# Decoder layer on eight cores: the logarithm's correction for the second half of the channels on VectorE instead of GpSimd

**Trace summary.** How to read it: one execution, slowest core, us unless ns; L and a number is a source line. 1 busy time by engine, 2 the same in 40 slices (tenths; PEclk the granted TensorE clock), 3 DMA queues, 4 the chain that set the end, 5 groups by cost and what they waited for, 6 DMA issues and landing times.

```text
span 244.4 us, 2725 instructions; the slowest of 8 cores (240.4 to 244.4 us)
## 1 busy us (share of the span) xinstructions
PE 202.7 (83%) x922; PEld 138.1 (57%) x922; DVE 202.5 (83%) x213; ACT 134.5 (55%) x264; POOL 141.0 (58%) x57
## 2 busy tenths in 40 slices
PE   7798989389685799949969999984398979899980
PEld 7322534255473756745665774754385679767630
DVE  0195799999999999999999999999994458666654
ACT  2375954752793552853664574375442787299320
POOL 1001695569969996999999999999400112000002
PEclk9999689958999555785875555795557799999997
DMA  6997593010130012021025000040005999700002
GB/s 150 293 262 252 77 299 142 19 69 0 43 43 22 23 43 43 0 43 46 1 80 178 21 27 0 0 151 20 0 0 157 268 322 347 284 0 4 0 1 86
DMA packets 6270, 23.33 MB, mean 95 GB/s; under 512 B 848, under 2 KB 1232, under 8 KB 4464
## 3 DMA queue, kind: packets, MB, share of 16 engines
q1 hardware_dynamic: 5504, 19.88, 27.5%
q10 hardware_dynamic: 752, 3.28, 4.4%
HBM read 22.60 MB, written 0.56 MB: 95 GB/s over the span
## 4 chain that ended last, share of the span: by engine, by line
PE 30%; POOL 25%; issue 20%; DVE 15%; ACT 5%; DMA 3%; POOLq 0%; DVEq 0%; ACTq 0%
POOL b_x L346 21%; PE bank L1085 6%; PE bank L1097 5%; PE bank L1106 5%; DVE h L695 4%; DVE h L632 4%; PE bank L1038 3%; DMA ctx_delta<-inT_dram 3%; POOL rs L352 2%; PE bank L946 2%; PE bank L996 2%; PE bank L978 2%; POOL nm L354 2%; DVE b_x L654 1%; DVE ctx_delta L660 1%
## 5 line engine op out<-in xcount | busy, mean ns | idle before, releaser
L346 POOL TENSOR_TENSOR b_x<-u,b_row 128x1024 f32<-128x1024 f32 x30 | 116.1, 3905 | 12.2 <-DVE h L695 7.0
L695 DVE TENSOR_TENSOR_SCAN h<-d_a,b_x 128x1024 f32<-128x1024 f32 x32 | 101.6, 3214 | 0.5 <-ACT d_a L466 0.5
L1106 PE MATMUL bank<-ones 128*128 128x128 f32 x164 | 27.6, 320 | 21.3 <-DVE acc L706 20.0
L466 ACT ACTIVATE d_a<-ctx_delta,a_neg 128x511 f32<-128x511 f32 x64 | 41.1, 728 | 4.3 <-issue 3.5
L1106 PEld LDWEIGHTS bank<-ones 128*128 128x128 f32 x164 | 24.4, 224 | 30.4 <-DVE acc L706 24.9
L474 ACT ACTIVATE probs<-bank,neg_max 128x128 f32<-128x128 f32 x64 | 18.3, 371 | 38.6 <-DVE neg_max L713 38.6
L1050 PE MATMUL bank<-ident,h 128*128 128x128 f32 x128 | 25.0, 361 | 0.0
L706 DVE SCALAR_TENSOR_TENSOR acc<-bank,c_cols,acc 128x512 f32<-128x512 f32 x32 | 22.3, 736 | 3.1 <-PE bank L1050 3.1
L996 PE MATMUL bank<-xT_k,qT 32*128 32x256 f32 x64 | 24.6, 518 | 0.0
L1019 PEld LDWEIGHTS bank<-v_aug,pT 128*128 128x128 f32 x128 | 22.4, 264 | 0.2 <-issue 0.2
L1050 PEld LDWEIGHTS bank<-ident,h 128*128 128x128 f32 x128 | 22.5, 195 | 0.0
(11 more groups left out here) (136 smaller groups left out, 286.6 us busy)
## 6 DMA issues: line engine op xcount, KB each, us to landing
w_raw<-w_dram SPq DMA_DIRECT2D x5, 1024.0 KB, 10.2
b_row<-b_scratch SPq DMA_DIRECT2D x16, 256.0 KB, 3.4
w_raw<-w_dram ACTq DMA_DIRECT2D x2, 1024.0 KB, 5.6
ctx_delta<-w_dram SPq DMA_DIRECT2D x2, 1024.0 KB, 10.4
u<-w_dram SPq DMA_DIRECT2D x2, 1024.0 KB, 11.8
xT_k<-xT_dram SPq DMA_DIRECT2D x1, 1024.0 KB, 11.8
x<-x_dram SPq DMA_DIRECT2D x1, 1024.0 KB, 17.5
xT_k<-w_dram SPq DMA_DIRECT2D x1, 1024.0 KB, 16.2
```

What stands on the lines that cost most here:

```text
L346: nc.gpsimd.tensor_tensor(b_x[:, n % 2, halves(i)], u[:, halves(i)], b_row[:, n % BROWS].unsqueeze(1).to_broadcast([P, EH, S]), ALU.mult)\
L466: last = nc.scalar.activation(da[:, n % 2, c, 1:S], delta[:, c, 1:S], ACT.Exp, scale=a_neg[:, c, n:n + 1])
L695: nc.vector.tensor_tensor_scan(flat(h[:, n % 2, halves(i)]), flat(da[:, n % 2, halves(i)]), flat(b_x[:, n % 2, halves(i)]), 0.0, ALU.mult, ...
L1106: mm(to[:, 0:P], ones[:], ones[:], start=True, stop=True)
```

**Timings so far.**

- time, median of 3 runs: 248.4 us (248.23 to 248.92)
- span of the profiled execution (core 7, the slowest): 244.4 us
- spans of the eight cores: 240.4 to 244.4 us
- busy TensorE / VectorE / ScalarE / GpSimd: 202.7 / 202.5 / 134.5 / 141.0 us
- chain of waits, shares: TensorE 30%, GpSimd 25%, issue 20%, VectorE 15%, ScalarE 5%

**Reference program.**

```python
x_dbl = einsum('ke,bel->bkl', x_proj_w, u)          # 16 rows for dt, 16 for B, 16 for C
delta = softplus(einsum('er,brl->bel', dt_proj_w, x_dbl[:, :DR]) + dt_proj_b[None, :, None])
A = -exp(A_log)
# for each of 16 states n, over the 512 positions t:
state = state * exp(delta_t * A[:, n]) + (delta_t * u_t) * B_t[n]
y_t += state * C_t[n]
```

**Modification.** The two operations of `lost` go from GpSimd into VectorE's `step_sizes`, which now treats both halves alike; they are issued behind `inputs(0, 0)`, just ahead of the sum that gives the second half's `delta`.

```diff
-            def lost():
-
-                half = halves(1)
-                pool.wait_ge(corr_done, 2)
-                nc.gpsimd.tensor_tensor(delta[:, half], exp_neg[:, half], delta[:, half], ALU.subtract).then_inc(lost_done, 1)
-                pool.wait_ge(lost_done, 1)
-                pool.wait_ge(relu_done, EC)
-                nc.gpsimd.tensor_tensor(relu[:, half], relu[:, half], delta[:, half], ALU.add).then_inc(lost_done, 1)
-
...
             for w in range(TT):
                 add_out_bias(w)
-            lost()
             for n in range(DS):
...
             def step_sizes(i):
 
                 half = halves(i)
-                if i == 0:
-                    dve.wait_ge(corr_done, 1)
-                    nc.vector.tensor_tensor(delta[:, half], exp_neg[:, half], delta[:, half], ALU.subtract).then_inc(corr_done, 1)
-                    dve.wait_ge(corr_done, EC // EH + 1)
-                    dve.wait_ge(relu_done, EH)
-                    nc.vector.tensor_tensor(relu[:, half], relu[:, half], delta[:, half], ALU.add).then_inc(corr_done, 1)
-                    dve.wait_ge(corr_done, EC // EH + 2)
-                else:
-
-                    dve.wait_ge(lost_done, 2)
+                dve.wait_ge(corr_done, i + 1)
+                nc.vector.tensor_tensor(delta[:, half], exp_neg[:, half], delta[:, half], ALU.subtract).then_inc(lost_done, 1)
+                dve.wait_ge(lost_done, 2 * i + 1)
+                dve.wait_ge(relu_done, EH * (i + 1))
+                nc.vector.tensor_tensor(relu[:, half], relu[:, half], delta[:, half], ALU.add).then_inc(lost_done, 1)
+                dve.wait_ge(lost_done, 2 * i + 2)
                 dve.wait_ge(ln_done, i + 1)
                 nc.vector.tensor_tensor(delta[:, half], relu[:, half], soft[:, half], ALU.add).then_inc(delta_done, 1)
```

**After the run.** New time over old: 0.9933, so faster.

| | before | after |
|---|---|---|
| time, median of 20 runs each | 248.62 us (246.09 to 253.14) | 246.59 us (244.32 to 248.26) |
| ratio, with its 95% interval | | 0.9933 (0.9911 to 0.9954) |
| span of the profiled execution, slowest core | 244.4 us | 244.3 us |
| VectorE: busy, instructions | 202.5 us, 213 | 200.8 us, 215 |
| GpSimd: busy, instructions | 141.0 us, 57 | 134.6 us, 55 |

A forecast was written before the change was run, and what follows sets the result against it. The prediction took VectorE's order of work, held up by GpSimd, to bound the kernel: 4.1 us off less 2.5 us on is 1.6 us, so 248.4 - 1.6 = 246.8 us, between 245.6 and 248.2.

The forecast's parts named there:

- VectorE waits out GpSimd's operations: In step_sizes, a 128x1024 f32 VectorE operation takes 1.22 us alone but 3.27, 3.26 and 3.44 us beside a GpSimd tensor_tensor.
- 4.1 us off: In the first half of step_sizes, two VectorE operations no longer wait behind GpSimd, which saves 4.1 us.
- 2.5 us on: In the second half, two added VectorE operations ahead of the sum cost 1.25 us each, 2.5 us together.
- One wait stays and only changes its place: In the second half, the wait of about 2.1 us behind GpSimd's b_x stays; the subtraction meets it instead of the sum.
- All of it reaches the end: From the second `delta` and the first scan on, everything comes 1.6 us earlier, through to the kernel's end.
- The clock of TensorE: Ahead of the scores, a shorter TensorE gap may keep its clock up; nothing added, since VectorE's order then binds.
- The way to the other side: At the input product, b_row transfers as late as 39.69 would save nothing and add 2.5 us, 250.9 us; slower 0.10.

**Why the prediction was right.**

The main cause of the 1.7 us: while GpSimd works on a tensor_tensor, VectorE's two-input operations stand still. Two such GpSimd operations cost VectorE more (2 x 2.04 us of waits) than making them itself (2 x 1.25 us), and the scans and all that follows start when VectorE is through. "To the first scan" means below the time from the start of VectorE's first subtraction of the correction to the start of its first scan.

- **VectorE waits out GpSimd's operations.** The claim was that the same 128x1024 operation takes 1.22 us alone and 3.3 us beside a GpSimd tensor_tensor. After the change it takes 1.22 us at both places. With two GpSimd operations on a buffer that nobody reads put back beside the change, both took 3.26 us again and the kernel 251.26 us against 248.74 us before. So the wait is shown to come from GpSimd's operations and not from waiting for their results. Four memsets of the same size in their place left VectorE's operations at 1.22 us and the kernel at 246.52 us. The Trainium skill says it on its page "SBUF — State Buffer", under "Who interferes with whom": a VectorE instruction with two SBUF inputs contends with a GpSimd instruction that reads SBUF, and not with one that only writes it. The traces agree on both sides, 3.26 us beside tensor_tensor and 1.22 us beside memsets; that it is the reading, and not something else in which the two differ, no run here shows.
- **4.1 us off.** That was the price of the two waits that go. With the second half's correction left out on both engines it took 12.44 us to the first scan, and 16.52 us in the kernel before: 4.08 us.
- **2.5 us on.** That was the price of two more operations on VectorE. With and without them, GpSimd having neither, it took 14.96 and 12.44 us to the first scan: 2.52 us.
- **One wait stays and only changes its place.** This is the wait behind GpSimd's first input product, the product with B that the scans take in. GpSimd's first input product starts with VectorE's in either kernel, and the operation behind takes 3.44 us before (the sum that gives `delta`), 3.43 us after (the subtraction), 3.43 us with the second half's correction left out (the sum again).
- **All of it reaches the end.** The net of 1.6 us was to shift everything. To the first scan it is 16.52 - 14.96 = 1.56 us; from there to the last scan on the chain of waits it is 129.16 us before and 129.24 after; and the ratio gives 1.7 us with an interval of 1.1 to 2.2 us. Behind the scans the single traces can't show it, as the cores of one execution differ there by 2.6 us; the times of whole runs do. With another 2.52 us taken out at the same place the ratio fell on to 0.9854, 3.6 us below before (2.3 to 4.9), which agrees with 4.08 us. And with two unread tensor_tensor on GpSimd in both kernels, the kernel that had the second half's correction on VectorE was 2.6 us slower than the one without it, for 2.53 us to the first scan.
- **The clock of TensorE.** A shorter gap in TensorE's work might have kept its clock up, and the prediction added nothing for it. The granted clock between 49 and 52.8 us and between 52.8 and 56.6 us was 0.60 and 0.51 of full speed before, 0.58 and 0.53 after. So it was the lower of the two levels (1.2 GHz, 0.5 of full speed) for most of this stretch either way, and the scan phase is equal within 0.1 us.
- **The way to the other side.** The transfers of the rows of B (`b_row`), which the input product reads, might have landed too late for its earlier start. After, VectorE's first input product started at 36.59, 0.1 us behind the end of the operation ahead of it, and before at 39.69, 0.1 us behind as well; it waited for no transfer. Issued at 25.11 and landing 7.1 us later in the median, the transfers had about 3.4 us to spare ahead of the 35.6 that was forecast, more than the prediction made of them.

The two stretches for the clock point, before and then after, with the engines' busy time, the granted clock (PEclk, third from the end), the DMA share and GB/s:

```profile
49.00:52.80 3.80, 3.23 (x7) 1.42 (x7) 3.80 (x2) 3.42 (x6) 1.48 (x2) 0.60 0.30 106
52.80:56.60 3.80, 3.80 (x10) 2.83 (x10) 3.80 (x5) 0.00 (x0) 3.80 (x2) 0.51 0.00 0
```

```profile
49.00:52.80 3.80, 3.80 (x9) 2.18 (x10) 3.80 (x2) 2.83 (x5) 1.85 (x1) 0.58 0.20 71
52.80:56.60 3.80, 3.80 (x10) 2.14 (x8) 3.80 (x5) 0.95 (x3) 3.80 (x2) 0.53 0.00 0
```

What stays open: the predicted 1.6 and the measured 1.7 us can't be told apart by runs whose times of one kernel spread over 4 us, and what in a GpSimd tensor_tensor holds VectorE up is told from memsets alone.

**What to carry to other kernels.**

Work given to GpSimd isn't free for VectorE when both have two-input operations on the same on-chip memory: compare the wait that it causes (2.05 us here) with the instruction that VectorE saves (1.25 us). In a trace the sign is a VectorE operation that is far longer than its own shape elsewhere and ends a little less than its plain duration behind the end of a GpSimd operation (1.1 us here, where the plain operation takes 1.22). The row shows the wait as busy time, so no list of waits has it. What cost nothing here was GpSimd work that only writes (the four memsets); that GpSimd pays off where VectorE has slack is an inference, and no run here tried it.

**What the runs showed beyond that.**

- A GpSimd tensor_tensor of 128x1024 f32 has about 2.2 us of work in it, and its row says 3.2 to 3.5 us because it too waits: in the changed kernel its first input product starts at 36.63 while VectorE's runs to 37.82, and ends at 40.08, 2.26 us behind that. On VectorE the same work takes 1.22 us. The Trainium skill's page "GPSIMD Engine Reference", under "4.1 Engine selection", says that GpSimd is about 2 times slower than VectorE for two-input elementwise operations; the trace agrees, 2.26 to 1.22 us being 1.9 times.
- Not only two-input operations of VectorE were held up. In the kernel that left out the second half's correction and had GpSimd make two unread tensor_tensor, GpSimd's additions of the output bias (L331) ran late on core 2 and overlapped VectorE's work: the two one-input tensor_scalar of 128x1024 f32 (L642) took 2.43 us together, and the subtraction behind them (L649) 2.29 us; on core 5 of the same run they took 1.29 and 1.22 us. From that subtraction core 2 took 17.58 us to the first scan, and core 5 took 16.49. The VectorE and then the GpSimd timeline of core 2:

```profile
28.07 2.43 DVE L642 TENSOR_SCALAR ctx_delta<-h 128x1024 f32<-128x1024 f32 x2
30.42 2.29 DVE L649 TENSOR_TENSOR ctx_delta<-h,ctx_delta 128x1024 f32<-128x1024 f32 x1
```

```profile
25.78 5.85 POOL L331 TENSOR_TENSOR x<-x,acc 128x512 f32<-128x512 f32 x4 [22.76 <-DMA x<-x_dram]
31.59 3.32 POOL L369 TENSOR_TENSOR wdT<-wdT 128x1024 f32<-128x1024 f32 x1
```
